# Gated convolution pair and Fourier layer on eight cores: 64x64 convolution products from one tile, and another order of the prologue

### What does this kernel compute?

```python
def _L0_conv_ref(x, ...):                      # x: (16, 32, 96, 96) f32
    pooled = x.mean(axis=(-2, -1))
    gate = softmax(pooled @ gate_w.T + gate_b)             # 7 experts
    kw1 = einsum('be,eoihw->boihw', gate, experts_w1) + conv1_w
    kb1 = gate @ experts_b1 + conv1_b
    kw2 = einsum('be,eoihw->boihw', gate, experts_w2) + conv2_w
    kb2 = gate @ experts_b2 + conv2_b
    out1 = relu(conv2d_same(x, kw1, kb1))                  # 3x3, a kernel for each image
    out2 = conv2d_same(out1, kw2, kb2)
    return x + out2
def _L1_conv_ref(x, weights_real, weights_imag):
    X = einsum('bcnm,in,jm->bcij', x, Px_f, Pt_f)          # 33x33 kept waves
    out = einsum('bcij,coij->boij', X, R)
    return real(einsum('boij,in,jm->bonm', out, Px_i, Pt_i))
x = x + _L0_conv_ref(_gn(x), ...)                          # _gn: one channel a group
x = x + _L1_conv_ref(_gn(x), ...)
```

### What was edited?

Every convolution product becomes a 64x64 one: it contracts half of the partitions (a "side") of the one unshifted tile, and the group offset of each half and side is taken in the read address. Two chunks are worked at once, one from each side, into two banks; after the first half of the steps they change sides, with a wait of TensorE on its own semaphore. There are 6 chunks of 3 to 5 groups instead of 5, on 5 banks taken in turn. The copies copy_ga and copy_ob on VectorE go; image 1 is normalised in f32 on VectorE instead of ScalarE. In the prologue the inverse root of the variance of image 0 is one power operation on GpSimd, the scales of the biases are computed after the gate matrix, the gate's exponential stands ahead of the normalisation, GpSimd's low parts wait for the first kernel, and conv1 stands ahead of the second kernel on TensorE.

```diff
...
-NCH = 5
+C1 = (0, 5, 10, 14, 18, 22, 25)
+C2 = (0, 4, 9, 13, 17, 21, 24)
+NCH = len(C1) - 1
+NCV = 5
...
+        g_b = sb("g_b", [P, 2, G + 2, WP], F16)
+        n_o32, n_o16 = NCH * CG * W, (G + 1) * WP
+        o_room = sb("o_room", [P, S * C * W])
...
@@ -155,7 +154,10 @@
         out_copies = t_hl[:].rearrange("p t n -> p (t n)").bitcast(F32)[:, 0:ZCH * 4 * W].rearrange("p (k n) -> p k n", k=ZCH)
 
         bank = [ctx.enter_context(nc.psum_tensor(f"bank{i}", [P, 512], F32)) for i in range(8)]
-        cv = bank[0:NCH]
+
+        def cv(phase, k):
+            return bank[(NCH * phase + k) % NCV]
+
         fw = bank[5:7]
         small_ps = bank[7]
...
                                             nrm2[:, S - 1, 0:1], nrm2[:, S - 1, 1:2], ALU.mult, ALU.add).then_inc(xn_pool, 1)
 
+            nc.gpsimd.memset(half[:], -0.5).then_inc(zeroed, 1)
             pool.wait_ge(zeroed, CLEARED)
-            for n in range(len(GN[0])):
+            pool.wait_ge(root_in, 1)
+            nc.gpsimd.tensor_tensor(rtmp[:, 1:2], rtmp[:, 0:1], half[:], ALU.pow).then_inc(root_done, 1)
+            pool.wait_ge(kw1_done, 1)
+            for n in range(GLV, len(GN[0])):
                 g_low(0, n)
...
             act.wait_ge(zeroed, CLEARED)
             nc.scalar.activation(unread[:], stat[:, 0:1], ACT.Exp)
             weight_squares()
+            gate_exps(0)
             normalise(0, 0)
             g_high(0, 0)
             normalise(0, 1)
-            gate_exps(0)
             g_high(0, 1)
             normalise(0, 2)
             g_high(0, 2)
             normalise(0, 3)
             g_high(0, 3)
-            for k in range(NCH):
-                relu(k, 0)
-            normalise(1, 0)
+            relu(0, 0)
+            relu(1, 0)
             gate_exps(1)
+            relu(2, 0)
+            relu(3, 0)
+            residual(0)
+            relu(4, 0)
+            relu(5, 0)
             g_high(1, 0)
-            normalise(1, 1)
             g_high(1, 1)
-            residual(0)
             residual(1)
...
                 dve.wait_ge(st_sum, s + 1)
                 step(nc.vector.bn_aggr(mv[:], st_ps))
-                y, f = rsqrt(mv[:, 1:2], EPS)
+                if s == 0:
+                    y, f = rtmp[:, 1:2], 1.0
+                    nc.vector.tensor_scalar(rtmp[:, 0:1], mv[:, 1:2], EPS, None, ALU.add).then_inc(root_in, 1)
+                    dve.wait_ge(root_done, 1)
+                else:
+                    y, f = rsqrt(mv[:, 1:2], EPS)
                 nc.vector.tensor_scalar(nrm[:, s, 3:4], y, f * GS, None, ALU.mult)
                 nc.vector.scalar_tensor_tensor(out=nrm[:, s, 4:5], in0=mv[:, 0:1], scalar=-f * GS, in1=y, op0=ALU.mult, op1=ALU.mult).then_inc(nrm_done, 1)
                 nc.vector.tensor_scalar(nrm[:, s, 0:1], y, f, None, ALU.mult)
...
-                a, b = GA[s][n]
-                dve.wait_ge(*GL[s][n])
-                nc.vector.tensor_copy(g_a[0:64, :, a:b, 1:W + 1], g_b[0:64, :, a:b, 1:W + 1])
-                nc.vector.tensor_copy(g_a[64:128, :, a + 1:b + 1, 1:W + 1], g_b[64:128, :, a:b, 1:W + 1]).then_inc(ga_done, 1)
+            def g_low(s, n):
+                dve.wait_ge(gh_done, len(GN[0]) * s + n + 1)
+                a, b = GN[s][n]
+                nc.vector.tensor_tensor(g_b[:, 1, a + 1:b + 1, 1:W + 1], norm[:, a:b], g_b[:, 0, a + 1:b + 1, 1:W + 1], ALU.subtract).then_inc(gl_vector, 1)
+
+            def normalise():
+                dve.wait_ge(gl_vector, GLV)
+                dve.wait_ge(gl_pool, len(GN[0]) - GLV)
+                for a, b in GN[1]:
+                    nc.vector.tensor_scalar(norm[:, a:b].rearrange("p g m -> p (g m)"), xin[:, 1, a:b].rearrange("p g m -> p (g m)"),
+                                            nrm[:, 1, 3:4], nrm[:, 1, 4:5], ALU.mult, ALU.add).then_inc(norm_done, 1)
 
             def gate_most(s):
                 dve.wait_ge(gate_sum, s + 1)
@@ -709,6 +727,8 @@
                 step(nc.vector.tensor_scalar(w_pow, wsq_ps, 1e-30, None, ALU.add))
                 step(nc.vector.tensor_scalar(w_rt.bitcast(I32), w_pow.bitcast(I32), -0.5, float(0x5F3759DF), ALU.mult, ALU.add))
                 nc.vector.tensor_scalar(w_sc, w_rt[:, 0:2], WS, None, ALU.mult)
+
+            def bias_scales():
                 step(nc.vector.reciprocal(w_inv, w_rt))
                 nc.vector.tensor_scalar(ps_sc[:, 0:1], w_inv[:, 0:1], w_rt[:, 2:3], OS / WS / GS, ALU.mult, ALU.mult)
                 nc.vector.tensor_scalar(ps_sc[:, 1:2], w_inv[:, 1:2], w_inv[:, 2:3], 1 / OS / WS, ALU.mult, ALU.mult)
@@ -728,19 +748,12 @@
...
             def add_residual(k, s):
                 dve.wait_ge(r_done, len(RN) * s + (1 if k < 2 else 2))
                 dve.wait_ge(c2_ps, NCH * s + k + 1)
-                a, b = groups(k)
+                a, b = C2[k:k + 2]
                 dst = xin[:, s, a:b].rearrange("p g m -> p (g m)")
-                nc.vector.scalar_tensor_tensor(out=dst, in0=cv[k][:, 0:W * (b - a)], scalar=ps_sc[:, 1:2], in1=dst,
+                nc.vector.scalar_tensor_tensor(out=dst, in0=cv(2 * s + 1, k)[:, 0:W * (b - a)], scalar=ps_sc[:, 1:2], in1=dst,
                                                op0=ALU.mult, op1=ALU.add).then_inc(x2_done, 1)
 
...
             gate_most(0)
             scales()
             gate_spread(0)
+            bias_scales()
             gates(0)
             biases(0)
-            copy_ga(0, 0)
+            g_low(0, 0)
             weights_high(0, 0)
             weights_low(0, 0)
-            copy_ga(0, 1)
+            g_low(0, 1)
+            prep_stats(1)
             weights_high(1, 0)
-            copy_ga(0, 2)
             weights_low(1, 0)
-            copy_ga(0, 3)
-            prep_stats(1)
-            copy_ob(0, 0)
-            copy_ob(1, 0)
-            copy_ob(2, 0)
             prep_norm(1)
-            copy_ob(3, 0)
             gate_most(1)
-            copy_ob(4, 0)
+            normalise()
             gate_spread(1)
             gates(1)
             biases(1)
-            g_low_first()
-            copy_ga(1, 0)
-            copy_ga(1, 1)
+            add_residual(0, 0)
             weights_high(0, 1)
-            add_residual(0, 0)
             weights_low(0, 1)
             add_residual(1, 0)
-            copy_ga(1, 2)
-            x2_stats(0, 0)
-            add_residual(2, 0)
-            add_residual(3, 0)
+            g_low(1, 0)
+            for k in range(2):
+                x2_stats(k, 0)
+            for k in range(2, 4):
+                add_residual(k, 0)
+                x2_stats(k, 0)
+            for k in range(4, NCH):
...
-            copy_ob(1, 1)
-            x2_stats(3, 0)
-            x2_stats(4, 0)
+            for k in range(4, NCH):
+                x2_stats(k, 0)
             x2_gather(0)
-            copy_ob(2, 1)
             x2_norm(0)
-            copy_ob(3, 1)
-            copy_ob(4, 1)
-            x2_stats(0, 1)
             t_low(0, 0)
             t_low(1, 0)
+            x2_stats(0, 1)
+            x2_stats(1, 1)
             t_low(2, 0)
-            x2_stats(1, 1)
             t_low(3, 0)
+            add_residual(3, 1)
             x2_stats(2, 1)
+            x2_stats(3, 1)
             t_low(4, 0)
-            x2_stats(3, 1)
             add_residual(4, 1)
+            add_residual(5, 1)
             x2_stats(4, 1)
+            x2_stats(5, 1)
             x2_gather(1)
             t_low(5, 0)
             x2_norm(1)
...
-                a = CG * k
-                steps = [(d, wp, gp) for wp in range(2) for d in range(DX) for gp in range(2 - wp)]
-                for n, (d, wp, gp) in enumerate(steps):
-                    if k == 0 and wp == 1 and d == 0:
-                        pe.wait_ge(kernel, 2 * s + 2)
-                    if midway and n == len(steps) // 2:
-                        midway()
-                    edge = dict(start=(n == 0), stop=(n == len(steps) - 1))
-                    nc.tensor.matmul(ps[0:64, 0:ng[0] * W], left[:, wp, d, :], lo[:, gp, a:a + ng[0], d:d + W], **edge)
-                    ins = nc.tensor.matmul(ps[64:128, 0:ng[1] * W], right[:, wp, d, :], hi[:, gp, a:a + ng[1], d:d + W], **edge)
-                ins.then_inc(signal, 1)
-
-            def conv1(k, s, midway=None):
-                if k == 0:
+            OFF1 = ((1, 1), (0, 1))
+            OFF2 = ((0, 1), (0, 0))
+
+            def bank_free(phase, k):
+                n = NCH * phase + k - NCV
+                if n >= 0:
+                    before, j = divmod(n, NCH)
+                    if before % 2 == 0:
+                        pe.wait_ge(oh_done, NCH * (before // 2) + j + 1)
+                    else:
+                        pe.wait_ge(x2_done, NCH * (before // 2) + j + 1)
+
+            def conv(phase, p, edges, tile, left, right, offs, kernel, signal, low_ready, midway):
+                s = phase // 2
+                ks = (2 * p, 2 * p + 1)
+                for k in ks:
+                    bank_free(phase, k)
+                steps = [(0, 0), (1, 0), (0, 1)]
```

(141 more changed lines are left out.)

62 lines of the change are left out of this document (21 added, 41 removed).

### What does the profiler show before the change?

The page is one execution under the profiler, slowest core; times in us unless marked ns, Lnnn a source line. Parts: engine busy times, 40 slices in busy tenths (PEclk is TensorE's granted clock), DMA queues, the critical chain, the costliest instruction groups (busy, mean ns, idle before and its releaser), DMA issues.

```text
span 128.9 us, 4085 instructions; the slowest of 8 cores (124.7 to 128.9 us)
## 1 busy us (share of the span) xinstructions
PE 98.2 (76%) x1721; PEld 68.4 (53%) x1721; DVE 101.2 (79%) x250; ACT 76.6 (59%) x132; POOL 37.2 (29%) x48
## 2 busy tenths in 40 slices
PE   0005738999993999999768999999978990999620
PEld 0003504455653466555425569999967951888510
DVE  3356698689999999989999779996796699489560
ACT  4003991039655997299649899998951942326600
POOL 6000274004651070048683460750000000001730
PEclk9999999999999599999999999999999999689975
DMA  3999999999999800019400006993075000003785
GB/s 82 204 272 298 333 335 343 317 316 329 332 334 328 295 20 5 0 40 222 106 5 0 0 0 174 255 246 78 0 204 166 7 5 0 5 0 105 213 251 174
DMA packets 13617, 20.63 MB, mean 160 GB/s; under 512 B 7072, under 2 KB 11680, under 8 KB 12576
## 3 DMA queue, kind: packets, MB, share of 16 engines
q1 hardware_dynamic: 13600, 20.38, 53.2%
HBM read 15.66 MB, written 4.72 MB: 158 GB/s over the span
## 4 chain that ended last, share of the span: by engine, by line
PE 40%; DVE 36%; ACT 7%; DMA 6%; issue 5%; POOL 2%; SPq 1%; DVEq 0%; POOLq 0%; ACTq 0%
PE bank L1000 11%; PE bank L1053 6%; PE bank L1202 6%; DMA xin<-in_x 6%; PE bank L1083 4%; PE bank L1067 4%; DVE o_room L735 4%; PE bank L1224 3%; DVE o_room L736 3%; DVE bst L647 3%; DVE u L800 2%; DVE norm L842 2%; DVE bst L752 2%; ACT wx L509 2%; DVE wx L828 2%
## 5 line engine op out<-in xcount | busy, mean ns | idle before, releaser
L1000 PE MATMUL bank<-o_room,kern 128*64 128x480 f16 (+1 forms) x90 | 20.7, 383 | 0.4 <-DVE o_room L736 0.4
L1001 PE MATMUL bank<-o_room,kern 128*64 128x480 f16 (+1 forms) x90 | 20.8, 384 | 0.0
L345 POOL TENSOR_TENSOR o_room<-o_room 128x480 f16<-128x480 f32 (+3 forms) x16 | 12.6, 790 | 22.3 <-ACT o_room L441 21.6
L1000 PE MATMUL bank<-g_a,kern 128*64 128x480 f16 x90 | 18.9, 367 | 0.0
L1001 PE MATMUL bank<-g_b,kern 128*64 128x480 f16 (+1 forms) x90 | 18.2, 359 | 0.0
L439 ACT ACTIVATE o_room<-bank,kb,wsc 128x480 f32<-128x480 f32 (+2 forms) x12 | 7.9, 680 | 13.0 <-PE bank L1001 13.0
L1000 PEld LDWEIGHTS bank<-o_room,kern 128*64 128x64 f16 x90 | 9.8, 115 | 8.9 <-issue 3.6
L1000 PEld LDWEIGHTS bank<-g_a,kern 128*64 128x64 f16 x90 | 9.7, 109 | 7.1 <-issue 0.3
L392 POOL TENSOR_TENSOR o_room<-t_hl,o_room 96x384 f32<-96x384 f32 x4 | 3.9, 994 | 32.4 <-ACT t_hl L539 32.4
L340 POOL TENSOR_TENSOR g_b<-norm,g_b 128x576 f16<-128x576 f32 (+1 forms) x5 | 7.3, 1459 | 20.0 <-ACT g_b L409 20.0
L1001 PEld LDWEIGHTS bank<-g_b,kern 128*64 128x64 f16 x90 | 9.7, 109 | 0.3
(11 more groups left out here) (146 smaller groups left out, 253.5 us busy)
## 6 DMA issues: line engine op xcount, KB each, us to landing
corn<-in_corners SPq DMA_DIRECT2D x6, 1088.0 KB, 20.3
corn<-in_corners SPq DMA_DIRECT2D x2, 1360.0 KB, 31.8
xin<-in_x SPq DMA_DIRECT2D x6, 384.0 KB, 7.6
x_scratch<-xin SPq DMA_DIRECT2D x8, 288.0 KB, 4.9
o_room<-x_scratch SPq DMA_DIRECT2D x16, 144.0 KB, 3.0
out<-o_room SPq DMA_DIRECT2D x2, 576.0 KB, 4.3
out<-o_room SPq DMA_DIRECT2D x4, 288.0 KB, 3.8
tab<-in_tables SPq DMA_DIRECT2D x1, 609.0 KB, 16.7
```

Of the source, the lines that this page charges most:

```text
L345: nc.gpsimd.tensor_tensor(dst[p0:p1, 1, a:b, 1:W + 1], o32[p0:p1, k, g0:g0 + b - a], dst[p0:p1, 0, a:b, 1:W + 1], ALU.subtract).then_inc(o ...
L1000: nc.tensor.matmul(ps[0:64, 0:ng[0] * W], left[:, wp, d, :], lo[:, gp, a:a + ng[0], d:d + W], **edge)
L1001: ins = nc.tensor.matmul(ps[64:128, 0:ng[1] * W], right[:, wp, d, :], hi[:, gp, a:a + ng[1], d:d + W], **edge)
```

### How long did it take before?

| | |
|---|---|
| time, median of 3 runs | 131.64 us (131.57 to 132.38) |
| profiled execution: its time, and the span of its slowest core | 130.95 us, 128.9 us |
| spans of the eight cores | 124.7 to 128.9 us |
| PE busy, PE weight loads busy | 98.2 us (76%), 68.4 us |
| DVE busy | 101.2 us (79%) |
| ACT busy, POOL busy | 76.6 us (59%), 37.2 us (29%) |
| chain that ended last | PE 40%, DVE 36%, ACT 7%, DMA 6%, issue 5%, POOL 2% |
| mean granted TensorE clock of the slowest core | 0.955 |

### What happened to the run time?

Run time went up by 3.4%.

The changed kernel takes 135.59 us (134.9 to 136.27), beside 132.01 us for the kernel before in the same comparison: a ratio of 1.034 (95% interval 1.024 to 1.043), slower. The change costs 3.4%, 4.4 us. The profiled execution took 136.21 us, its slowest core 134.4 us.

A forecast was written before the change was run, and what follows sets the result against it. The first 80 us were held set in turn by a VectorE chain and TensorE's products: 6.4 - 8.5 + 4.7 = 2.6 us earlier at the Fourier columns, so 131.64 becomes about 129.0 us, range 126.0 to 132.0.

The forecast's parts named there:

- The start of the convolutions: Prologue: first convolution at about 19.5 us instead of 25.89, 6.4 us earlier, with conv1 ahead of the second kernel.
- the small VectorE operations: Prologue: two VectorE operations of 1.05 and 1.23 us beside GpSimd's work; GpSimd silent there was to shorten the prologue.
- The first kernel product: Prologue, TensorE: at about 16 us instead of 19.78, with GpSimd silent, bias scales later and the root in one operation.
- the second kernel's products: TensorE: the second kernel product, 2 us, falls behind the start of the convolutions and takes back that much.
- The pace of the products: Convolutions: four 64x64 products side by side at 0.20 us per 480-column step; a phase takes 9.6 us.
- Weight loads: Convolutions: four loads and products overrun a step; 216 steps at 0.03 us more, dearer side changes: 7 us; slower 0.13.
- The drains and the uneven pairs: Convolutions: twelve side changes at 0.2 to 0.25 us, 2.7 us; pairs of 5, 4, 4 groups, 2 us in four phases.
- The wait for the second statistics: Conv1 of image 1: the second statistics stand there about 2 us before VectorE can have them.
- The gate's wait and the half clock behind it: Image 1: the 1.9 us gate wait shrinks, and the half-clock stretch behind it, worth about 1.8 us.
- 1 us of waits that would vanish: Before the Fourier columns: some waits on copies go, 1 us.
- What follows stays as it is: From the start of the Fourier columns (79.66 us before) to the end: no change.

### Why was the prediction wrong?

It forecast 129.0 us, 126.0 to 132.0, and faster at 0.70; the time was 135.59 us, 3.4% slower than the kernel before.

**The main cause.** The change put work into an order in which TensorE stands for another engine: at the sum of image 0's second statistics, which the change moved from the last convolution of image 1 into the one ahead of it (1.94 us idle, and a clock at the lower level for 3.4 us behind it in five of eight cores), and at the transposes that wait for the f16 low parts that VectorE makes of the chunks transposed before, which the change put behind two statistics (1.57 us). With the statistics matmul one pair later the kernel took 133.33 us, 1.4% over the kernel before; with the low parts taken ahead of the two statistics as well, 132.09 us, level with it (ratio 1.000, 0.994 to 1.006). So undoing these two places of the order gives back the whole loss of 3.4%, 4.4 us. A third place is inside the kernel products of image 1 while the corner weights of the Fourier layer are loaded, where the profile names no engine that TensorE waits for; the wait for ScalarE's normalisation was in the kernel before too, at 1.58 us against 0.87 to 1.02. With the last of those loads held back and ScalarE's sums of squares moved behind the transposes, two edits together, the kernel took 129.55 us, 1.2% faster than the kernel before. The convolution by 64x64 products was the same in all these kernels. None of the four edits was tried on the kernel before, so it stays open how much it would gain from those that it could use, the squares above all.

**The start of the convolutions** was forecast 6.4 us earlier and came 5.4 us earlier. Of the forecast parts, the small VectorE operations without GpSimd beside them fell from 1.05 and 1.23 us to 0.17 and 0.31 us. The Trainium skill, "Trainium Architecture — The Big Picture", section "What this means for kernel authors", says that VectorE and GpSimd share one port pair and lock each other out of it; the traces agree with their 1.05 and 1.23 us beside a GpSimd operation and 0.17 and 0.31 us without. The first kernel product came at 16.78 us and not at 16, as TensorE stood until 12.19 us for the load of the small inputs. But the credit was given to the wrong part: with the prologue's old order put back, and the first two low parts left with VectorE, the two operations were as short, the first kernel product came at 17.12 us, and the time was 135.19 us, no longer than with the new order. Moving the second kernel's products (forecast 2 us, measured 1.5) behind the first convolution only moves them within the same row of TensorE.

**The pace of the products** was right. Four 64x64 products run side by side: a pair of chunks of 4 groups is 18 steps of 0.164 us, 2.95 us, and its row lasts 3.41 us, of which some 0.17 us are the overhang of the last product and 0.29 us the drain, TensorE's wait for its own last product at the change of sides, with the refill behind it. The Trainium skill, "TensorEngine Tiling (Array Packing)", section "Available Configurations", lists four tiles of 64x64; the trace agrees, with four products in each step of 0.164 us. Weight loads, the risk named in the prediction, cost nothing: the step of 384 columns is 0.164 us before and after. The sum of that risk was also wrong as written: 7 us more on 129.0 us are 136.0 us and not 133.5. That 136.0 lies close to the 135.59 us measured is chance, as what it stood for didn't happen.

**The drains and the uneven pairs** were forecast at 2.7 and 2 us, the drain as an estimate that no row of the kernel before shows. In the trace the four convolutions' own work is 36.0 us before (81 steps of 0.204 and 9 of 0.164 us in the two of an image, twice) and 41.2 us after (18 steps of 0.204, 36 of 0.164 and three drains of 0.24 us in each of four), 5.2 us more against 4.7. With 24 more drains, at 0.27 us each, the kernel took 138.03 us, by the ratios only 2.1 us more of 6.4: where TensorE waits anyway, more work in front of the wait is partly free. That is also why the terms of one engine's row can't simply be added.

**The wait for the second statistics** was forecast at 2 us and is 1.94 us idle. What the prediction left out is what follows it: in five of eight cores the granted clock falls (0.59 in the 4 us from 54 us on in the slowest), and steps of 0.20 us take 0.40, 1.7 us in all.

**The gate's wait and the half clock behind it** were to give back 1.9 us of waiting and 1.8 us of clock. The gate's wait did go, with the drop at 42 us. But the drop only changed its place, to behind the new wait at 54 us: the kernel before loses 1.7 us by it in five of its eight cores, and so does the changed kernel. This step failed outright: the 1.8 us of clock were not given back, as another wait of the same length took the place of the one removed.

**Waits that the prediction had no term for**: 0.86 and 1.11 us for issue in the slowest core (0.49 to 1.98 us inside the kernel products over the eight cores), 1.57 us for low parts. The forecast also counted 1 us of waits that would vanish and none that would arise. These 3.5 us, with the 1.8 us of clock, are most of the 7.2 us by which the Fourier columns missed their forecast (2.6 us earlier forecast, 4.6 us later measured, in the slowest core). The 2224 matmuls for 1721, with as many weight loads, need more blocks of instructions (17 packets of 16 KB in the changed kernel, 13 before). From 30 to 50 us the slowest core of the changed kernel fetched three, at 35, 42 and 46 us, amid the loads of the corner weights at 98% of the DMA engines, and stood for issue until 37.39 and 44.68 us; the kernel before fetched one, at 44.5 us, and has no such stop there.

**"What follows stays as it is"** held but for 0.9 us: from the columns' start to the end the slowest core takes 50.1 us, 49.2 before.

### What carries over to other kernels?

When a change gives an engine more instructions or another order, go through its list item by item and ask of each matmul that waits for another engine when that engine can be done: here the statistics matmul stood 1.94 us because it had been moved forward by a convolution, and one pair later it stood not at all. Removing the gate's wait gave no clock back here, as another wait of the same length had come in. A rewrite that ends level or slower may be good all the same: here moving three small pieces of work and one load made 129.55 us of 135.59. And moving a load away from a crowded stretch pays only if its reader moves too: with the corner loads held and ScalarE's squares left where they were the kernel took 134.84 us, 2.6% over the kernel before, and with the squares moved as well 1.2% under it.

### What did the runs show of the hardware?

TensorE stood for nothing that the profile names while data loads filled the DMA engines, and only where its instructions were dense. In the stretch from 38 to 45 us it was idle for 1.1 us under a DMA share of 0.98 and never under 0.03, and the stretch of the kernel products fell from 3.02 to 4.66 us down to 1.69 us in every core. Under a like load, 0.93 in the slowest core from 38 to 45 us, the kernel before, with two products a step instead of four, has no such stop in any core; and with 24 more waits of TensorE for its own last product put into the convolutions, at a DMA share of 0.87 to 0.96 from 40 to 45 us, the idle time there fell from 0.49 to 1.98 us to at most 0.69 us. The Trainium skill, "Runtime: NRT & Kernel Launch", section "Instruction fetch mechanics", says that the cost of crossing a block of instructions is mostly hidden; if these stops are such crossings, it was not hidden here, at 0.5 to 2.8 us idle in one place. That a fetch waits behind the data packets is the reading that fits; the runs show the dependence on the load and on the density of instructions, not the queue itself. Stops of up to 1.41 us that stayed at 36 to 38 us, where the load was already falling, are not explained by the share alone.

The lower clock did not follow each long wait: behind the same wait of 1.94 us the granted clock fell in five cores of one execution, and in two more with that wait it stayed at 1.00.
